# Three query stripes of each head group made inside the attention steps instead of ahead of them

### What does this kernel compute?

```python
x = x + attn_a(layernorm(x))   # 16 heads of 64, rotary q and k, S = 2048, E = 1024
x = x + ffn(layernorm(x))      # a 1024x1024 matrix built of small factors
x = x + attn_b(layernorm(x))   # one head over 1024 channels, masked by decay
x = x + ffn(layernorm(x))
# attn_a:
q = rope(x @ w_q.T); k = rope(x @ w_k.T); v = x @ w_v.T
att = softmax(einsum('bqhd,bkhd->bhqk', q, k) / sqrt(64))
y = einsum('bhqk,bkhd->bqhd', att, v) @ w_o.T
```

### What was edited?

Of the sixteen units ahead of step 0 the last three, q stripes 1 to 3 of group 0, go into steps 0 to 2. The k and q units of the later groups each move on by three steps, and k stripe 3 changes places with q stripe 0; v units stay. The last three q units thus lie in steps 24 to 26. In the first sequence the products w4 to w6 go out of step 31 and follow it, together with w7. Key stripes are waited for one at a time (at key tiles 0, 4, 8 and 12), not all four at key tile 0. Weight loads are issued after the step's eighth score tile, in another distribution over the steps: wo in steps 30 and 31 (was 28 to 31), the blocks of bqT after step 31 (was 24 to 31). The w results get staging buffers of their own.

```diff
-               ("k", 0, 2), ("q", 0, 0), ("v", 0, 6), ("v", 0, 7), ("k", 0, 3), ("q", 0, 1), ("q", 0, 2), ("q", 0, 3)]
+               ("k", 0, 2), ("q", 0, 0), ("v", 0, 6), ("v", 0, 7), ("k", 0, 3)]
...
-        pre = [("v", 0, m) for m in range(8)] + [("k", 0, s) for s in range(4)] + [("q", 0, s) for s in range(4)]
+        pre = [("v", 0, m) for m in range(8)] + [("k", 0, s) for s in range(4)] + [("q", 0, 0)]
+
+    kq = []
+    for g in range(4):
+        kq += [("q", g, s) for s in (1, 2, 3)]
+        if g < 3:
+            kq += [("k", g + 1, 0), ("k", g + 1, 1), ("k", g + 1, 2), ("q", g + 1, 0), ("k", g + 1, 3)]
+    late = [("a", i, 0) for i in range(8)] + [("u", 0, 0)] + [("w", i, 0) for i in range(4)]
...
-        if g < 3:
-            us = [("k" if j < 4 else "q", g + 1, j % 4), ("v", g + 1, j)]
+        us = [kq[n]] if n < len(kq) else []
+        if n < 24:
+            us.append(("v", n // 8 + 1, n % 8))
         elif seq == 0:
-            us = [late[2 * (n - 24)], late[2 * (n - 24) + 1]]
-        elif seq == 1 and n >= 27:
+            us += [late.pop(0) for _ in range(2 - len(us))]
+        elif n >= 27:
...
+POST = [("w", i, 0) for i in range(4, 8)]
+
+BK_AT = {4: 0, 5: 1, 6: 2, 7: 3, 12: 4, 13: 5, 14: 6, 15: 7}
+
+
+TSLOT = [0, 1, 0, 1] + [(u - 2) % 4 for u in range(4, 16)]
+TILES_START = {24: (0, 1), 25: (2,), 26: (3,), 27: (4, 5), 30: (10,), 32: (14, 15)}
+TILES_MID = {27: (6,), 28: (7, 8), 29: (9,), 30: (11,), 31: (12, 13)}
+WP_AT = {27: (0, 1, 2), 28: (3, 4, 5), 29: (6, 7)}
+WO_AT = [{30: (0, 1, 2, 3), 31: (4, 5, 6, 7)}, {24: (0, 1, 2), 25: (3, 4, 5), 26: (6, 7)}]
...
+    "rw": {2: "SAFFF", 3: "SFFF", 4: "SFFA", 5: "SAFFA", 6: "SAFA", 7: "SAFFA", 8: "SAFA", 9: "SAFFA", 10: "SAAA",
+           11: "SAAAA", 12: "SAAA", 13: "SAFFFA", 14: "SAFFFF", 15: "SFAFFF", 16: "SAFFFAF", 17: "SAAFFAA"},
+    "r": {2: "SAFFF", 3: "SFFF", 4: "SFFA", 5: "SAFFA", 6: "SAFA", 7: "SAFFA", 8: "SAFA", 9: "SAFFA", 10: "SAAA",
+          11: "SAAAA", 12: "SAAA", 13: "SAA", 14: "SA", 15: "SA", 16: "SAA", 17: "SAAAA"},
...
-                    if kt == 0:
-                        if n % 8 == 0:
-                            for st in range(4):
-                                key = (seq, uindex[seq][("k", g, st)])
-                                t.wait_ge(rdma[rope_no[key] % 2].sem, rdma[rope_no[key] % 2].at((key, 3)))
...
+                    if n % 8 == 0 and kt % 4 == 0:
+                        key = (seq, uindex[seq][("k", g, kt // 4)])
+                        t.wait_ge(rdma[rope_no[key] % 2].sem, rdma[rope_no[key] % 2].at((key, 3)))
```

More of the change, by code:

```diff
@@ L60, in fill_plan @@
         pre = [("v", 0, 0), ("v", 0, 1), ("k", 0, 0), ("v", 0, 2), ("v", 0, 3), ("k", 0, 1), ("v", 0, 4), ("v", 0, 5),
-               ("k", 0, 2), ("q", 0, 0), ("v", 0, 6), ("v", 0, 7), ("k", 0, 3), ("q", 0, 1), ("q", 0, 2), ("q", 0, 3)]
+               ("k", 0, 2), ("q", 0, 0), ("v", 0, 6), ("v", 0, 7), ("k", 0, 3)]
     else:
-        pre = [("v", 0, m) for m in range(8)] + [("k", 0, s) for s in range(4)] + [("q", 0, s) for s in range(4)]
+        pre = [("v", 0, m) for m in range(8)] + [("k", 0, s) for s in range(4)] + [("q", 0, 0)]
[5 more added lines that the diff above has]
+    late = [("a", i, 0) for i in range(8)] + [("u", 0, 0)] + [("w", i, 0) for i in range(4)]
     steps = []
-    late = [("a", i, 0) for i in range(8)] + [("u", 0, 0)] + [("w", i, 0) for i in range(7)]
     for n in range(NSTEP):
-        g, j = n // 8, n % 8
-        us = []
-        if g < 3:
-            us = [("k" if j < 4 else "q", g + 1, j % 4), ("v", g + 1, j)]
+        us = [kq[n]] if n < len(kq) else []
+        if n < 24:
+            us.append(("v", n // 8 + 1, n % 8))
         elif seq == 0:
-            us = [late[2 * (n - 24)], late[2 * (n - 24) + 1]]
-        elif seq == 1 and n >= 27:
+            us += [late.pop(0) for _ in range(2 - len(us))]
+        elif n >= 27:
             us = [("o", 2 * (n - 27) + w, 0) for w in range(2)]
@@ L86 @@
             10: "SAAFF", 11: "SAAFF", 12: "SAAFF", 13: "SAAFF", 14: "SAFFF", 15: "SAFFF", 16: "SAAAAA", 17: "SAAAA"},
-    "none": {2: "SA", 3: "S", 4: "SAA", 5: "SAAA", 6: "SA", 7: "SAAA", 8: "SA", 9: "SAAAA", 10: "SAAA", 11: "SA",
-             12: "SAAA", 13: "SA", 14: "SAAA", 15: "SA", 16: "SA", 17: "SAAAA"},
+    "rw": {2: "SAFFF", 3: "SFFF", 4: "SFFA", 5: "SAFFA", 6: "SAFA", 7: "SAFFA", 8: "SAFA", 9: "SAFFA", 10: "SAAA",
+           11: "SAAAA", 12: "SAAA", 13: "SAFFFA", 14: "SAFFFF", 15: "SFAFFF", 16: "SAFFFAF", 17: "SAAFFAA"},
+    "r": {2: "SAFFF", 3: "SFFF", 4: "SFFA", 5: "SAFFA", 6: "SAFA", 7: "SAFFA", 8: "SAFA", 9: "SAFFA", 10: "SAAA",
+          11: "SAAAA", 12: "SAAA", 13: "SAA", 14: "SA", 15: "SA", 16: "SAA", 17: "SAAAA"},
 }
@@ L208, in rdst, with stage, wout @@
             return kbuf(u[1], pp, rows, a, b) if u[0] == "k" else qy(2 * u[1] + pp, rows, a, b)
-        def stage(par, i):
-            o = 4096 + (par * 2 + i) * 512
-            return R6b[:, o:o + 512]
+        def stage(par):
+            return R6b[:, 4096 + par * 512:4608 + par * 512]
+        def wout(no):
+            return R3[:, 15360:16384] if no % 2 else R6b[:, 5120:6144]
         XS = R6[:, 3072:4096]
@@ L217, in wslot @@
         def wslot(u):
-            return WQK[:, u % 4 * 1024:u % 4 * 1024 + 1024]
+            return WQK[:, TSLOT[u] * 1024:TSLOT[u] * 1024 + 1024]
         def bkc(c):
@@ L386, in build_nc @@
         PRE_BANKS = [[(0, 1), (2, 3), (4, 5), (0, 1), (2, 3), (6, 7), (0, 1), (2, 3), (4, 5), (6, 7), (0, 1), (2, 3),
-                      (0, 1), (2, 3), (4, 5), (6, 7)],
-                     [((0, 1), (2, 3), (4, 5))[i % 3] for i in range(16)]]
+                      (0, 1)],
+                     [((0, 1), (2, 3), (4, 5))[i % 3] for i in range(13)]]
         def step_pair(n):
@@ L442, in unit_list @@
             if seq == 0:
-                lst += [("post", 0, ("w", 7, 0), (6, 7))]
+                lst += [("post", w, u, (6, 7)) for w, u in enumerate(POST)]
             return lst
@@ L459, in last_pre @@
         def last_pre(seq, banks):
-            return max([k for k in range(16) if units[seq][k][3] == banks], default=None)
+            return max([k for k in range(len(plans[seq][0])) if units[seq][k][3] == banks], default=None)
         def wait_evicted(eng, seq, i):
@@ L513, in pool_rope, with pool_block @@
             g.wait_ge(uv.sem, uv.at((seq, i)))
-            g.tensor_tensor(out=stage(par, 1), in0=rope_t(2), in1=rope_t(3), op=ALU.add).then_inc(
+            g.tensor_tensor(out=stage(par), in0=rope_t(2), in1=rope_t(3), op=ALU.add).then_inc(
                 r_add.sem, r_add.up((seq, i)))
             g.wait_ge(r_add.sem, r_add.at((seq, i)))
[L518 to L528, removed]
+        def pool_block(g, seq, kind, gr):
+            g.wait_ge(un.sem, un.at((seq, uindex[seq][(kind, gr - 1, 7 if kind == "v" else 3)])))
+            if kind == "v":
+                g.dma_start(out=wvb, in_=wv_d[gr]).then_inc(wv_ld.sem, wv_ld.up((seq, gr)))
+            elif kind == "k":
+                g.dma_start(out=wkb, in_=wk_d[gr]).then_inc(wk_ld.sem, wk_ld.up((seq, gr)))
+            else:
+                g.dma_start(out=wqb, in_=wq_d[gr]).then_inc(wq_ld.sem, wq_ld.up((seq, gr)))
         def pool_ffn_weight(g, ci):
@@ L558, in pool_weight_tile @@
         def pool_weight_tile(g, u):
-            if u < 4:
-                g.wait_ge(un.sem, un.at((0, uindex[0][("k" if u < 2 else "q", 3, 3)])))
+            if u < 2:
+                g.wait_ge(un.sem, un.at((0, uindex[0][("k", 3, 3)])))
+            elif u < 4:
+                g.wait_ge(un.sem, un.at((0, uindex[0][("a", u - 2, 0)])))
+            elif u < 6:
+                g.wait_ge(un.sem, un.at((0, uindex[0][("q", 3, 3)])))
             else:
@@ L564, in pool_weight_tile @@
             src = bqT_d[u] if u < 8 else bvT_d[u - 8]
-            g.dma_start(out=wslot(u), in_=src).then_inc(wst_ld[u % 4].sem, wst_ld[u % 4].up(u))
+            g.dma_start(out=wslot(u), in_=src).then_inc(
+                wst_ld[TSLOT[u]].sem, wst_ld[TSLOT[u]].up(u))
         def pool_first_norm(g, i):
@@ L583, in pool_replicas, with pool_loads @@
             g.wait_ge(reps.sem, reps.at(0))
[L585 to L591, removed]
+        def pool_loads(g, seq, n):
+            blocks = {1: ("k", 1), 3: ("q", 1), 9: ("k", 2), 11: ("q", 2), 17: ("k", 3), 19: ("q", 3)}
+            if n in blocks or n >= 24 or seq == 0 and n in BK_AT:
+                g.wait_ge(sc_m.sem, sc_m.at((seq, n, 7)))
+            if n in blocks:
+                pool_block(g, seq, *blocks[n])
+            if seq == 0 and n in BK_AT:
+                c = BK_AT[n]
+                g.dma_start(out=bkc(c), in_=bkT_d[:, c * 1024:(c + 1) * 1024]).then_inc(wab_ld[0].sem, wab_ld[0].up(c))
+            if seq == 0 and n in WP_AT:
+                if n == 27:
+                    g.wait_ge(un.sem, un.at((0, uindex[0][("q", 3, 3)])))
+                for c in WP_AT[n]:
@@ L592, in pool_late_loads @@
```

(86 more changed lines are left out.)

### What does the profiler show before the change?

The page is one execution under the profiler, slowest core; times in us unless marked ns, Lnnn a source line. Parts: engine busy times, 40 slices in busy tenths (PEclk is TensorE's granted clock), DMA queues, the critical chain, the costliest instruction groups (busy, mean ns, idle before and its releaser), DMA issues.

```text
span 2339.2 us, 45002 instructions; the slowest of 8 cores (2322.8 to 2339.2 us)
## 1 busy us (share of the span) xinstructions
PE 2160.0 (92%) x15256; PEld 1065.0 (46%) x15256; DVE 1162.0 (50%) x1696; ACT 1415.0 (60%) x1808; POOL 734.2 (31%) x588
## 2 busy tenths in 40 slices
PE   2899899989989999999998999999989699999998
PEld 1455455544434444444444555555544244444443
DVE  4455556764447542423433565656544653243353
ACT  4499898988854443223211998989998554322321
POOL 2555465554312211321236232323201221232122
PEclk9999999999989999999998999999999899999999
DMA  9511213347747640211285111120156664022132
GB/s 225 114 28 38 51 41 76 89 86 152 180 104 200 195 121 29 73 48 44 59 169 118 28 37 40 33 44 22 37 139 217 169 181 120 1 72 68 26 87 81
DMA packets 209307, 213.26 MB, mean 91 GB/s; under 512 B 148801, under 2 KB 158529, under 8 KB 208834
## 3 DMA queue, kind: packets, MB, share of 16 engines
q1 hardware_dynamic: 195026, 176.29, 28.3%
q0 software_dynamic: 13584, 33.57, 8.5%
q10 hardware_dynamic: 480, 0.53, 0.1%
HBM read 128.80 MB, written 50.07 MB: 76 GB/s over the span
## 4 chain that ended last, share of the span: by engine, by line
PE 76%; DVE 6%; DMA 5%; issue 4%; SPq 3%; POOL 2%; ACT 2%; DVEq 0%; ACTq 0%; POOLq 0%
PE ps L397 76%; DMA D<-D 2%; SPq L951 1%; ACT R L1035 1%; DMA R<-x 1%; POOL R L509 1%; SPq L731 1%; DMA vpscr<-R 1%; DVE R L1169 1%; DVE R L1172 1%; DVE R L1173 1%; POOL R L573 1%; DVE nst_b L410 1%; DVE nst_b L411 1%; DMA WVO<-wo 0%
## 5 line engine op out<-in xcount | busy, mean ns | idle before, releaser
L397 PE MATMUL ps<-R 64*128 64x512 bf16 (+2 forms) x9304 | 1535.1, 379 | 43.4 <-DMA R<-R 11.6
L1035 ACT ACTIVATE R<-ps 128x1024 bf16<-128x1024 f32 x1024 | 1001.4, 1024 | 165.1 <-PE ps L397 145.2
L397 PEld LDWEIGHTS ps<-R 64*128 64x128 bf16 (+2 forms) x9304 | 657.8, 96 | 747.0 <-issue 212.0
L397 PE MATMUL ps<-WVO,R 64*128 64x256 bf16 (+3 forms) x2488 | 297.4, 309 | 85.0 <-DMA R<-R 50.1
L397 PE MATMUL ps<-R,WQK 64*128 64x512 bf16 (+1 forms) x2176 | 362.4, 385 | 14.3 <-DVE R L1206 9.5
L509 POOL TENSOR_TENSOR R<-R 128x512 bf16<-128x512 f32 x128 | 180.3, 1428 | 470.7 <-DVE R L1169 469.9
L1221 DVE RECIPROCAL D<-D 128x512 f32<-128x512 f32 x62 | 207.8, 3351 | 192.9 <-DMA D<-D 192.9
L422 ACT ACTIVATE nst_m<-nst_m,sm 128x1 f32<-128x1 f32 x128 | 37.6, 294 | 389.8 <-DVE nst_m L416 389.7
L397 PEld LDWEIGHTS ps<-WVO,R 64*128 64x128 bf16 (+1 forms) x2488 | 163.3, 97 | 209.3 <-issue 117.8
L397 PE MATMUL ps<-R,D 128*128 128x512 bf16 x1024 | 233.1, 381 | 26.6 <-DMA D<-D 16.9
L397 PEld LDWEIGHTS ps<-R,WQK 64*128 64x128 bf16 (+1 forms) x2176 | 133.4, 96 | 144.4 <-issue 29.5
(11 more groups left out here) (113 smaller groups left out, 1262.3 us busy)
## 6 DMA issues: line engine op xcount, KB each, us to landing
R<-x SPq DMA_DIRECT2D x54, 512.0 KB, 5.0
xscr<-R SPq DMA_DIRECT2D x32, 512.0 KB, 3.0
D<-D SPq DMA_DIRECT2D x124, 128.0 KB, 2.3
R<-xscr SPq DMA_DIRECT2D x24, 512.0 KB, 4.4
out<-R SPq DMA_DIRECT2D x24, 512.0 KB, 3.4
R<-R SPq DMA_DIRECT2D x256, 32.0 KB, 1.9
WQK<-x SPq DMA_DIRECT2D x10, 512.0 KB, 5.0
x1scr<-WQK SPq DMA_DIRECT2D x10, 512.0 KB, 5.0
```

The lines of the kernel that those rows point to most:

```text
L397: return t.matmul(out, lhsT, rhs, start=start, stop=stop, skip_group_check=True, **kw)
L1035: sc.activation(out=P(n * 16 + kt), in_=PS[kt % 2][:, :], func=AF.Exp, scale=0.125).then_inc(ex.sem, ex.up((seq, n, kt)))
```

### How fast was the old version?

| what | before |
|---|---|
| time, median of 3 runs | 2350.58 us (2338.39 to 2525.82) |
| the profiled execution | 2340.84 us, span of its slowest core 2339.2 us |
| TensorE busy | 2160.0 us (92% of the span) |
| ScalarE busy | 1415.0 us (60%) |
| VectorE busy | 1162.0 us (50%) |
| GpSimd busy | 734.2 us (31%) |
| TensorE's part of the chain that ended last | 76% |

### What was predicted before the run?

TensorE was taken as nearly full inside the steps, the chain of rotations as last to end ahead of step 0. Terms -11 - 8 + 15 = -4 us from about 2344 us gave 2340 us, range 2322 to 2357.

### Faster or slower?

Run time went up by 1.4%.

The changed kernel took 2374.08 us (median of 4 runs, 2369.56 to 2379.02) beside 2348.47 us for the kernel before on the same chip: a ratio of 1.0141, 95% interval 1.0108 to 1.0173. It is slower, by 1.4%, and lies outside the range that was forecast.

What follows compares the result with a forecast made beforehand.

Steps and rivals of the forecast that it cites:

- I count both as even: First sequence: loads bunched in steps 30, 31 and behind cost about what lighter steps 24 to 26 win back; net zero.
- strongest way to the other side: Bunched wo and bqT loads delay w stores, weight tiles or row-wise first loads: three stalls like the 5.83 us one, 2358 us.
- The start of the first sequence: Ahead of step 0: first scores at about 92 us, not 102.25, plus perhaps 1 us at the first fill: 11 us less.
- The start of the second: Second sequence's step 0: with 2 us for transfers, scores start at about 1272.5 us, not 1280.21: 8 us less.
- Behind step 31: First sequence: three w units pushed out behind step 31, about 5 us each with uncovered evictions and hand-overs: 15 us added.
- Steps 24 to 26 of the second sequence: The three moved q units land in these steps, without fills and taken to be set by ScalarE: no cost.

### Why was the prediction wrong?

The forecast was 2340 us, a small gain, as the sum of 11 us saved at the start of the first sequence's steps, 8 us at the second's, and 15 us added behind step 31, with the steps between taken as even. The kernel took 2374.08 us, 1.4% more than before.

**The main cause.** The step that failed was "I count both as even", the claim that in steps 24 to 31 of the first sequence lighter early steps and bunched late loads cancel. These steps cost 34 us more than before. The main cause is one letter of the new order of pieces: the row that steps 24 to 26 follow hands out 33 fills (pieces of a unit) where the two units of a step have 32. Fills come from one list, so each of the three steps draws the next unit one fill forward, and nothing draws it back. The rows are laid out so that no fill stands where an eviction or a rotation is still under way; one to three places early, the first fill of a unit stands right in that time, and TensorE holds back the scores and values that stand behind it in its program. On core 3 its waits for such evictions, from step 24 to the output, went from 14.7 us in 4 waits to 30.2 us in 15; with the surplus fill removed they were 9.4 us in 7. With that one fill removed, and nothing else altered, the kernel took 2344.73 us, a ratio of 0.997 (0.9925 to 1.0016) to the kernel before, where the changed kernel has 1.0141. With the fills otherwise rearranged but 33 of them kept, it took 2388.89 us (1.0194); so rearranged with 32 of them, 2333.93 us (0.997). The prediction took the new row for what it was meant to be; the diff showed it, and it wasn't counted.

**The second cause: late weight tiles.** The early fills also want their tiles of the weights (bqT and bvT, 256 KB each) early, and the tiles were already late. In the kernel before, all four slots that hold such tiles were free for them by step 24. The moved q stripes hold the q weights, and with them two slots, until step 26, and requests stand in GpSimd's program behind its norm of the other sequence's rows, 3.78 us, that waits for the drain of the step before (25.0 us of idling ahead of it at the worst), or behind requests for wp, another weight. TensorE waited 27.0 us for tiles. With the tiles asked for at the start of the step, some a step sooner, and the surplus left in, the ratio was 1.0029 (0.999 to 1.0067), which also takes back nearly the whole loss; with both mended it was 0.9913 (0.9867 to 0.9958). By these ratios the surplus alone is worth some 40 us, the late tiles alone 26, and both together 53, as they overlap: without the surplus the waits for tiles fell from 27.0 to 16.4 us. The prediction's strongest way to the other side, bunched loads that make stores or tiles late, for 2358 us, named such waits, but was too small and did not name the surplus. It was right in part: the longest wait, 11.68 us, was for a tile that took 18.5 us to land beside three pieces of wp and six loads of 512 KB. The moment of the request mattered as well: with the tiles asked for first no wait for one was left. The Trainium skill, "DMA: Bandwidth & Descriptors", section "Anatomy of one DMA — SWDGE (gpsimd) path", puts a transfer from GpSimd at 2.0 us and the bytes over 436 GB/s; an estimate by it for a tile of 256 KB is 2.6 us. The trace doesn't agree for this crowded stretch: 6.3 us at the least, 9.2 in the median, 19.7 at the most from request to landing, and the measurement decides.

**The start of the first sequence: right in kind, too large.** 11 us were forecast, 8 came (first exponential 103.1 to 95.0 us). The transfers after the add of q stripe 0 were put at 3 us, and the scores started 6.6 us after it: beside a weight block of 512 KB asked for in the same microsecond, the four small transfers took 4.3 us in the median from issue to landing.

**The start of the second: right in kind, too large.** 8 us were forecast, 4.7 came. The transfers of q stripe 0 were put at 2 us, and the scores started 3.96 us after its add's end (1306.07 against 1302.11), though no weight block stood beside them: 1.9 us to landing, and the last of the four was issued 1.9 us after the add.

**Behind step 31: mis-sized.** 15 us were forecast for the three w units pushed out, 23.6 us came in the changed kernel (median of the cores; 27 on core 3, which is told here), and 21 when the other causes were mended. In the trace one unit is 3.96 us of matmuls, and the next starts 1.83 us after them: 5.8 us each, 17 in all. The rest is a wait of 5.91 us for a tile, one eviction that waited for a store (3.43 us of idling, not 1.83), and, behind that idling, one unit partly at the lower clock: its 32 matmuls took 5.31 us and not 3.96. The granted clock from 710 to 720 us was 0.83 in the mean, a mixture of its levels of 1.2 and 2.4 GHz, where it was 1.00 from 720 to 730.

**What the prediction didn't see at all** was a gain: steps 0 to 23 became shorter by 14.9 and 5.7 us in the two sequences. Much of it lies in steps that open a group of heads: step 8 of the first sequence went from 22.9 to 17.2 us, steps 8 and 16 of the second from 21.6 and 20.7 to 17.8 and 17.2 (step 16 of the first stayed near 21). In the two of the second sequence, the transfers that swap the drained sums no longer share their moment with two weight blocks, but with one. With the new plan in the second sequence alone and the requests left where they were, steps 0 to 23 gained nothing (403.5 against 402.3 us), which points to the moved requests; they were not run alone. Without this gain the miss would have been larger, by an estimate from the two figures up to 20 us.

**Steps 24 to 26 of the second sequence** were to cost nothing, being set by ScalarE. They took 47.2 us, and 45.1 before (15.7, 15.6 and 15.9 us where it was 15.1, 15.0 and 15.0).

### What carries over to other kernels?

Where one engine's program is woven from rows by hand, count the pieces that each row takes against the pieces that the work has; a surplus of one in a row used by three steps moved every later piece into a gap that was left open on purpose, and with late tiles cost more than the change brought. When a producer is moved later, look at what its buffers were free for: here two of four slots. Put a request for data ahead of work that waits, in the program of the engine that issues it; and keep large loads away from the moment of a small transfer that a chain waits for.

### What was not expected of the hardware?

- How much two weight blocks hold up a small transfer. The swap of the drained sums is two transfers of 128 KB, and the reciprocal usually waits about 3.1 us for them (3.07 and 3.10 in the traces); beside two weight blocks it waited 7.45 us, beside one 4.97. From issue to landing the two took 2.3 us in the median, 5.6 and 6.7 beside two blocks, 3.4 and 4.2 beside one; as some other swaps, with no block near, took 4.2 too, the price of two blocks is clear and that of one is not. The transfers of 32 KB that follow an add took 1.9 us from issue to landing alone and 4.3 beside one weight block.
- The granted clock was lower in the stretch with the long waits. Windows of the changed kernel, core 3: us, busy time of PE, weight loads, DVE, ACT and POOL with their instructions, granted clock, share of the DMA engines, GB/s.

```profile
562.00:628.00 66.00, 40.37 (x330) 18.47 (x328) 21.58 (x28) 34.07 (x37) 13.48 (x13) 0.87 0.57 132
628.00:692.00 64.00, 54.88 (x466) 25.39 (x464) 27.49 (x33) 47.38 (x52) 19.93 (x19) 0.98 0.52 109
```

The stretch with the waits of 8.54 and 11.68 us has a mean granted clock of 0.87, a mixture of the two levels of 1.2 and 2.4 GHz; from 628 us on it is 0.98. Behind step 31 it was 0.83 from 710 to 720 us, where the unit behind 3.43 us of idling ran, and 1.00 from 720 to 730, behind idling of 1.83 us. The waits themselves are the larger part of the loss: busy time was 122 ns a matmul in the first stretch (40.37 us for 330) and 118 in the second (54.88 for 466).
